# Two state space stages with reordered beginnings, their convolution copies one unit later, and 64 contraction rows for the scores of the second cross attention

## The diff under test

In both Mamba stages, at the beginning: the diagonal matrices for the third convolution block are made after the first copy of the in-projection and all others after the silu; the decays of units 0 and 1 come before the softplus inputs of blocks 2 and 3; the order of the three PSUM pairs is changed so that the first is free early. In the first stage the inversions of the deviations of sequences 1 to 3 move from before VectorE's convolutions to unit 4. In the second stage the rows of sequences 1 to 3 that come from DRAM land in other tiles than the B and C rows, and the queue waits for the first of them alone before it goes on. In the units: ScalarE copies a convolution out one unit after the one in which TensorE makes it, and the softplus exponential of 4 blocks is two of 2 blocks each, one unit earlier for the first. In the cross attention: rows 49 to 63 and 113 to 127 of keys and queries are zeroed by 8 DMAs, and from the second sequence on the scores contract 64 rows instead of 49.

```diff
-    m.a = [k.psum[:, 2 * i:2 * i + 2, :] for i in range(RING_A)]
+    m.a = [k.psum[:, 2 * i:2 * i + 2, :] for i in (2, 0, 1)]
...
 def mamba_home(m, b):
-    return m.row[:, b, 0, :, :].rearrange("p a (t c) -> p (a t) c", c=D)
+    place = m.row[:, 0, 0, :, :] if b == 0 else (m.sz, m.xc, m.dt)[b - 1][:, 4:6, :]
+    return place.rearrange("p a (t c) -> p (a t) c", c=D)
 def mamba_sp(k, m, sp):
     if m.rnd:
         for b in range(B):
             sp.dma_start(mamba_home(m, b), k.DR["m0res"][T * b:T * b + T, :].rearrange("(t p) c -> p t c", p=128)).then_inc(*m.home_in[b].up)
-        sp.wait_ge(*m.home(B - 1))
+        sp.wait_ge(*m.home(0))
...
@@ mamba_pe
         if g == 0:
-            if s:
-                pe.wait_ge(*m.gated(s - 1))
+            pe.wait_ge(*(m.gated(s - 1) if s else m.diag(1)))
...
@@ mamba_act
-    for j in range(12):
-        act.activation(m.dg[:, j, :], k.ident, ACT.Identity, scale=pv(k, L + "cw", 16)[:, 4 + j:5 + j])
+    cw = pv(k, L + "cw", 16)
+    mamba_item_act(k, m, act, "in", 0, 0)
+    for j in range(8, 12):
+        g = act.activation(m.dg[:, j, :], k.ident, ACT.Identity, scale=cw[:, 4 + j:5 + j])
+    g.then_inc(*m.diag.up)
+    for j in range(1, 4):
+        mamba_item_act(k, m, act, "in", 0, j)
+    mamba_silu_act(k, m, act, 0)
+    for j in range(8):
+        act.activation(m.dg[:, j, :], k.ident, ACT.Identity, scale=cw[:, 4 + j:5 + j])
     for j in range(4):
         g = act.activation(m.dg[:, 12 + j, :], k.ident, ACT.Identity, scale=pv(k, L + "D", 4)[:, j:j + 1])
     g.then_inc(*m.diag.up)
-    for j in range(4):
-        mamba_item_act(k, m, act, "in", 0, j)
-    if m.rnd == 0:
-        for j in range(1, B):
-            x_stats_act(k, act, 4 * m.rnd + j)
-        act.activation(m.t0[:, 4:NT], k.xmv[:, 4:NT, 1], ACT.Sqrt).then_inc(*m.dev.up)
-    mamba_silu_act(k, m, act, 0)
     mamba_item_act(k, m, act, "xp", 0, 0)
     mamba_item_act(k, m, act, "dt", 0, 0)
     mamba_soft_act(k, m, act, 0, 0, 0, 1)
-    for j in range(1, 4):
-        mamba_item_act(k, m, act, "dt", 0, j)
-    act.wait_ge(*m.drawn(LEAD - 1))
+    mamba_item_act(k, m, act, "dt", 0, 1)
     act.wait_ge(*m.a_neg(0))
     act.wait_ge(*m.zeros(1))
+    act.wait_ge(*m.drawn(mamba_use("in", 0, 3)))
     mamba_decay_act(k, m, act, 0)
+    act.wait_ge(*m.drawn(mamba_use("dt", 0, 1)))
     mamba_decay_act(k, m, act, 1)
+    for j in range(2, 4):
+        mamba_item_act(k, m, act, "dt", 0, j)
     mamba_soft_act(k, m, act, 0, 1, 1, 4)
     for i in range(PER * B):
         b, n = i // PER, i % PER
         if i + 2 < PER * B:
             mamba_decay_act(k, m, act, i + 2)
+        for item in mamba_items(i - 1) if i else []:
+            if item[0] == "conv":
+                mamba_item_act(k, m, act, *item)
         for item in mamba_items(i):
-            mamba_item_act(k, m, act, *item)
-        if m.rnd and i == 1:
+            if item[0] != "conv":
+                mamba_item_act(k, m, act, *item)
+        if i == 1:
             for j in range(1, B):
                 x_stats_act(k, act, 4 * m.rnd + j)
+            if m.rms:
+                act.activation(m.t0[:, 4:NT], k.xmv[:, 4:NT, 1], ACT.Sqrt).then_inc(*m.dev.up)
...
-        if n == 25 and b + 1 < B:
-            mamba_soft_exp_act(k, m, act, b + 1, 0, 4)
+        if n in (24, 25) and b + 1 < B:
+            mamba_soft_exp_act(k, m, act, b + 1, 2 * (n - 24), 2 * (n - 24) + 2)
         if n == 26 and b + 1 < B:
-            mamba_soft_log_act(k, m, act, b + 2, 0, 4)
+            mamba_soft_log_act(k, m, act, 3 * b + 5, 0, 4)
...
@@ mamba_dve
         for j in range(1, B):
             dve.wait_ge(*k.x_in[j](0))
             x_stats_dve(k, dve, j)
-        for j in range(1, B):
-            x_inverse_dve(k, dve, j)
-            dve.wait_ge(*k.inv_dev(j))
-        mamba_rms_dve(k, m, dve, 1, slice(4, NT))
-        mamba_shift_dve(k, m, dve)
     for ob in range(3):
         mamba_conv_dve(k, m, dve, ob)
...
-        if m.rnd and i == 4:
+        if i == 4:
             for j in range(1, B):
                 x_inverse_dve(k, dve, 4 * m.rnd + j)
             dve.wait_ge(*k.inv_dev(4 * m.rnd + B - 1))
+            if m.rms:
+                mamba_rms_dve(k, m, dve, 1, slice(4, NT))
             mamba_shift_dve(k, m, dve)
...
@@ x1_scores_pe
+    if b == 1 and u == 0:
+        pe.wait_ge(*m.padded(7))
+    rows = 64 if b else 49
     for i in range(2):
         lo = 64 * i
-        p = pe.matmul(ps[:, i, 0:W], kk[lo:lo + 49, g, 128 * kt:128 * kt + 128], q[lo:lo + 49, g, 128 * kt:T], start=True, stop=True)
+        p = pe.matmul(ps[:, i, 0:W], kk[lo:lo + rows, g, 128 * kt:128 * kt + 128], q[lo:lo + rows, g, 128 * kt:T], start=True, stop=True)
...
+def x1_padding_sp(k, m, sp):
+    sp.wait_ge(*m.none_in(0))
+    zeros = m.none[0:15, :].unsqueeze(1).to_broadcast([15, 16, T // 2])
+    for buf in (m.kk[1], m.q[1], m.kk[0], m.q[0]):
+        for i in range(2):
+            sp.dma_start(buf[64 * i + 49:64 * i + 64, :, :].rearrange("p g (a c) -> p (g a) c", a=2).bitcast(F32), zeros).then_inc(*m.padded.up)
@@ xattn1_sp
     x1_max_sp(k, m, sp, 0)
+    x1_padding_sp(k, m, sp)
```

More of the change, by code:

```diff
@@ L225, in mamba_make @@
     m.xc_in = c(L + "xc", 4 * B)
-    m.soft = c(L + "softplus_tail", 2 * B + 2)
+    m.soft = c(L + "softplus_tail", 4 + 3 * (B - 1))
     m.dt_in, m.u_in = c(L + "dt", 4 * B), c(L + "u", 4 * B)
@@ L233, in mamba_make @@
     m.met = c(L + "h_C_pool", MET[n])
-    m.diag = c(L + "diagonals", 1)
+    m.diag = c(L + "diagonals", 2)
     m.direct = c(L + "D_x", 4 * B)
@@ L393, in mamba_conv_pool @@
         pool.wait_ge(*m.drawn(mamba_use("in", b, 0)))
+        if m.rnd and b == 1:
+            pool.wait_ge(*m.home(2))
         if s >= SIX:
@@ L430, in mamba_pool @@
             if n == 28:
-                pool.wait_ge(*m.soft(2 * (b + 1) + 3))
+                pool.wait_ge(*m.soft(3 * b + 6))
             mamba_dt(k, m, pool, 4 * (b + 1) + n - 28)
@@ L540, in mamba_soft_act @@
     mamba_soft_exp_act(k, m, act, b, lo, hi)
-    mamba_soft_log_act(k, m, act, n, lo, hi)
+    mamba_soft_log_act(k, m, act, 2 * n, lo, hi)
 def mamba_soft_exp_act(k, m, act, b, lo, hi):
@@ L549, in mamba_soft_log_act @@
 def mamba_soft_log_act(k, m, act, n, lo, hi):
-    act.wait_ge(*m.soft(2 * n))
+    act.wait_ge(*m.soft(n))
     act.activation(m.tmp[:, lo:hi, :], m.tmp[:, lo:hi, :], ACT.Ln, bias=k.one).then_inc(*m.soft.up)
@@ L2595, in xattn1_make @@
     m.oT = al([128, 2, T], "oT")
+    m.none = al([16, T // 2], "zeros")
+    m.none_in, m.padded = c("x1zeros", 1), c("x1rows_padded", 8, 16)
     m.scr = k.dram("x1scr", [B - 2, 2, 2, 48, 8, T])
@@ L3058, in xattn1_pool @@
                        pattern=[[-1, 128]], channel_multiplier=1).then_inc(*m.mf_in.up)
+    pool.memset(m.none[:, :], 0.0).then_inc(*m.none_in.up)
     pool.memset(m.one8, 1.0).then_inc(*m.ones_in.up)
```

## The computation

```python
def _mamba(h, in_proj_w, conv_w, conv_b, x_proj_w, dt_proj_w, dt_proj_b, A_log, D, out_proj_w):
    xz = h @ in_proj_w.T                                  # 256 -> 1024
    x, z = jnp.split(xz, 2, axis=-1)
    xc = conv_b                                           # 4 taps along the sequence
    for k in range(D_CONV):
        xc = xc + xpad[:, k:k + L, :] * conv_w[:, k]
    xc = jax.nn.silu(xc)
    dt, Bm, Cm = jnp.split(xc @ x_proj_w.T, [DT_RANK, DT_RANK + D_STATE], axis=-1)
    dt = jax.nn.softplus(dt @ dt_proj_w.T + dt_proj_b)
    A = -jnp.exp(A_log)
    deltaA = jnp.exp(dt[..., None] * A)                   # 512 channels x 16 states
    deltaBu = (dt * xc)[..., None] * Bm[:, :, None, :]
    # h = deltaA * h + deltaBu along the sequence;  y = sum over states of h * C
    y = (y + D * xc) * jax.nn.silu(z)
    return y @ out_proj_w.T
# cross attention of layer 1: 16 heads of 16, softmax(q k^T / 4) v with a causal mask, over 512 positions
```

## Baseline

| what | value |
|---|---|
| median of 3 runs | 2821.45 us (2817.66 to 2832.27) |
| the profiled execution's own time | 2842.08 us |
| its span in the trace | 2840.3 us |
| PE, DVE, ACT, POOL busy | 86%, 74%, 53%, 36% of the span |
| granted TensorE clock, mean | 0.909 |
| chain that ended last, by engine | PE 42%, DVE 26%, ACT 12%, issue 8%, POOL 8% |

### One profiled run, no edit

How to read it: one execution, slowest core, us unless ns; L and a number is a source line. 1 busy time by engine, 2 the same in 40 slices (tenths; PEclk the granted TensorE clock), 3 DMA queues, 4 the chain that set the end, 5 groups by cost and what they waited for, 6 DMA issues and landing times.

```text
span 2840.3 us, 31738 instructions
## 1 busy us (share of the span) xinstructions
PE 2442.2 (86%) x10916; PEld 1587.7 (56%) x10916; DVE 2112.2 (74%) x3160; ACT 1494.1 (53%) x2616; POOL 1030.5 (36%) x749
## 2 busy tenths in 40 slices
PE   5989887688998899968995798897779998899998
PEld 2333432367777565747884234333334444799998
DVE  4899999799996465437894899999865553567776
ACT  5676574355664222325884765766314335367773
POOL 1989998200000000010221599988612135100004
PEclk8999998899999799978997899999878757899999
DMA  4032140580000000012331320303073131255653
GB/s 175 1 120 69 51 144 0 169 276 1 24 1 1 35 1 30 9 65 100 137 127 52 120 96 24 120 22 108 0 121 97 43 62 62 86 183 210 213 205 93
DMA packets 99562, 245.33 MB, mean 86 GB/s; under 512 B 9165, under 2 KB 63321, under 8 KB 92234
## 3 DMA queue, kind: packets, MB, share of 16 engines
q1 hardware_dynamic: 86490, 220.46, 23.7%
q0 software_dynamic: 5376, 14.70, 1.6%
q10 hardware_dynamic: 7536, 8.13, 1.1%
HBM read 187.96 MB, written 48.81 MB: 83 GB/s over the span
## 4 chain that ended last, share of the span: by engine, by line
PE 42%; DVE 26%; ACT 12%; issue 8%; POOL 8%; DMA 1%; SPq 1%; ACTq 1%; POOLq 1%; DVEq 0%
DVE psum L748 7%; PE psum L493 5%; PE psum L109 5%; PE psum L111 4%; PE psum L110 4%; POOL bu L368 4%; PE psum L116 3%; ACT WH L3325 3%; POOL ch L409 2%; ACT g L3472 2%; PE psum L1406 2%; DVE ch L763 2%; PE psum L1392 2%; PE psum L2777 2%; DVE ch L748 2%
## 5 line engine op out<-in xcount | busy, mean ns | idle before, releaser
L368 POOL TENSOR_TENSOR bu<-u,row 128x1024 f32<-128x1024 f32 x254 | 595.5, 2357 | 157.6 <-DMA row<-Ascr 54.5
L493 PE MATMUL psum<-ch,ident 128*128 128x512 f32 x1024 | 518.5, 640 | 120.4 <-DVE ch L763 63.9
L748 DVE TENSOR_TENSOR_SCAN psum<-psum,bu 128x1024 f32<-128x1024 f32 x210 | 479.9, 2285 | 36.2 <-ACT psum L585 35.0
L493 PEld LDWEIGHTS psum<-ch,ident 128*128 128x128 f32 x1024 | 193.5, 202 | 409.7 <-issue 174.0
L585 ACT ACTIVATE psum<-dt,A 128x511 f32<-128x511 f32 x512 | 332.2, 681 | 0.4
L763 DVE TENSOR_TENSOR ch<-psum,row 128x1024 f32<-128x1024 f32 x210 | 256.6, 1222 | 5.7
L3472 ACT ACTIVATE g<-psum,bias 128x256 f32<-128x256 f32 x248 | 101.1, 470 | 133.8 <-PE psum L111 129.7
L3294 POOL DMA_INDIRECT R<-m1res,gi x26 | 26.1, 1005 | 340.0 <-DMA m1res<-ob 323.8
L109 PE MATMUL psum<-WH,hs 128*128 128x256 f32 x496 | 145.3, 293 | 4.9 <-DVE hs L3552 2.2
L109 PE MATMUL psum<-xT,WH 128*128 128x256 f32 x496 | 142.4, 287 | 7.6 <-DVE xT L3515 7.6
L1760 POOL MEMSET ones<- 128x128 f32 x1 | 0.2, 204 | 407.1 <-ACTq L3617 407.1
(11 more groups left out here) (418 smaller groups left out, 6214.7 us busy)
## 6 DMA issues: line engine op xcount, KB each, us to landing
W<-in_m1W SPq DMA_DIRECT2D x24, 2052.0 KB, 8.7
row<-Ascr SPq DMA_DIRECT2D x64, 512.0 KB, 5.5
row<-Bscr SPq DMA_DIRECT2D x64, 512.0 KB, 5.5
m1buf<-zt SPq DMA_DIRECT2D x8, 2048.0 KB, 16.7
W<-in_m0W SPq DMA_DIRECT2D x16, 1024.0 KB, 5.4
m1res<-ob ACTq DMA_DIRECT2D x23, 256.0 KB, 5.2
m0buf<-zt SPq DMA_DIRECT2D x2, 2064.0 KB, 19.5
xe<-m0buf SPq DMA_DIRECT2D x8, 516.0 KB, 8.0
```

The lines of the kernel that those rows point to most:

```text
L368: e.tensor_tensor(m.bu[i % 3][:, :, :], u, m.row[:, g, 0, :, :], ALU.mult).then_inc(*m.fed.up)
L493: p = pe.matmul(m.y, k.ident, m.ch[i % RING_C][:, j, :], start=False, stop=g == UNITS - 1 and j == 1)
L748: dve.tensor_tensor_scan(to, flat, m.bu[i % 3][:, :, :].rearrange("p a n -> p (a n)"), 0.0, ALU.mult, ALU.add).then_inc(*m.scan.up)
```

## Measured

The edit hardly moved the run time (-0.39%).

The changed kernel takes 2812.65 us (median of 15 runs, 2809.59 to 2819.31) beside 2825.28 us (15 runs, 2817.66 to 2842.74) for the kernel before: a ratio of 0.9961, 95% interval 0.9947 to 0.9976, so 11 us less (7 to 15). 29.5 us were forecast.

What follows compares the result with a forecast made beforehand. It took a serial chain to bound the first Mamba beginning, VectorE the units, and TensorE at 1.2 GHz the cross attention. 8 + 6 + 13 + 3 = 30 us, so 2821.5 - 30 = 2792 us, range 2762 to 2815.

Steps and rivals of the forecast that it cites:

- the beginning of the first state space stage: First Mamba stage's start: x-projection 7 us earlier without the deviations, reordered decays about 1 us more; -8 us.
- that of the second: Second Mamba stage's start: freeing the queue, and the first in-projection copy ahead of the diagonals, give -6 us.
- 13 from the units: Mamba units, both stages: later convolution copies and the halved exponential cut VectorE's waits for decays; net -13 us.
- off the path: Cross attention: the 8 zeroing transfers were taken to be off the path, with no cost in the sum.
- The clock term: Cross attention: 64 rows save no work; whether TensorE's clock is granted more often is open; -3 us, mean of both cases.
- 33 us of VectorE's waits for ScalarE's decays: Mamba units: 16.6 us of waits read for one stage, as much again taken for the second; most of it removed.
- part would return: Mamba units: part of the removed 33 us comes back as waits for GpSimd's inputs, leaving -13 us.
- the step on the x-projection: First Mamba stage's start: convolutions begin once the deviations are gone, so the x-projection comes 7 us earlier.

## Review

### Why the kernel became 11 us faster where 29.5 us were forecast

The forecast was 8 us from the beginning of the first state space stage, 6 from that of the second, 13 from the units, 3 from the cross attention's clock, and nothing lost. The direction was right and the size was not. What the change brought is, by the traces, some 9 us at the beginnings of the two state space stages and 3 us in their units (8 us for both in the timed runs, 2 to 14), and 12 us from 64 rows in the cross attention, less 9 to 12 us that the zeroing cost. Two steps made most of the miss: the zeroing transfers, taken to be off the path, and the units, which gave 3 us of 13. The beginnings fell short by 5 us, and the rows gave some 9 more than the 3 forecast for the clock.

**The main cause of the miss: zeroing ahead of a load that was needed soon.** The forecast took the 8 zeroing transfers to be off the path. They took the issuing queue 17.8 us (6.43 and 11.39), and the context load of sequence 2 stood behind them in the same queue. It was issued 22.2 us after the maxima instead of 1.9, and TensorE stood 7.9 us until it landed; the first sequence of scores took 72.1 us instead of 63.8. With the zeroing moved behind that load, and nothing else changed, the kernel took 2800.5 us, 12 us less than 2812.7, a ratio of 0.9927 to the kernel before. On the kernel before, with the attention's part alone, the same move turned 0.9989 into 0.9957, 9 us by the two ratios. Each difference has a wide interval of its own (0 to 19 and 1 to 17 us), but all five traces with the zeroing ahead of the load have this wait (5.8 to 8.2 us), and none of the four others has it. What the move gave beyond the 8 us of the wait no run explains. The step that failed read the transfers by what waits for them (a wait one sequence later) and not by what stands behind them in the queue.

**The clock term was too small.** The forecast put -3 us, as a mean of a better and a worse clock. With the zeroing out of the way, 64 rows instead of 49 were worth 12 us on the kernel before (6 to 18), and on the changed kernel 16 us by the medians (2816.3 with 49 rows and no zeroing, 2800.5 with 64 rows; 12 by the ratios, 2 to 23). The median granted clock of these executions was 0.9145 and 0.923, and on the kernel before 0.915 and 0.9205. The rows change neither the columns nor the order of the matmuls, so the clock is the likely way by which they act, but the traces of single executions show it only in part. Sequences 1 to 3 of the scores took 190.5 and 190.7 us in the two traces with 64 rows and the zeroing moved, and 215.2, 196.4 and 195.7 us in the three with 49 rows. In one pair of these traces sequences 1 and 2 ran at 0.87 and 0.84 with 64 rows, and at 0.71 and 0.60 with 49; another trace with 49 rows ran at 0.89 and 0.73. Why the clock should rise with the rows no run shows. The two levels are 1.2 and 2.4 GHz in all traces. In one stretch of the kernel before TensorE shows 30.00 us busy of 30 at a granted clock of 0.50. The Trainium skill, "TensorE: Matmul & The Clock Gate", section "What's actually happening", says that the throttled state is the default and that activity releases it; in this stretch the trace does not agree, and the measurement decides. With the zeroing ahead, 64 rows kept only 4 us (2812.7 against 2816.6), which is not clear of the scatter.

**The units: gained at unit 22, given back at unit 25.** The forecast took 33 us of VectorE's waits for ScalarE's decays, over both stages, as mostly removable, and 13 as the net gain. Of the 16.6 us that it read for one stage, 3.7 lay in the first units. In the other units these waits fell only from 12.8 to 8.1 us a stage, 9.4 us in all, and VectorE's waits for TensorE rose from 7.4 to 10.3 us in the first stage and from 6.5 to 7.7 in the second. Copying a unit later did bring the next decays 1.3 us earlier at unit 22 of each hand-over (5.0 to 3.7 us between scans). But the gate of unit 24 stands where it stood, 14.1 us after the start of the scan of unit 21: it needs TensorE's sums, and TensorE, in order, has the x-projection of 3.63 us in front of them and dt matmuls of 1.12 us between them. Units 24 to 25 grew from 3.9 to 5.2 us, six times out of six. With GpSimd's product of unit 21 given to VectorE they took 4.7 us and TensorE had no gap left; with the exponential whole again they stayed at 5.2 us, so the halves are not the reason. From unit 10 to the last unit the first stage took 416.4 us before and 416.7 after, the second 416.4 and 413.3 (means of three traces with the old code and four with the new): 3 us in all. The forecast did say that part would return, but as waits for GpSimd, and not nearly so much.

**The beginnings: 9 us of 14.** Up to unit 10 the first stage gained 5.9 us and the second 3.5, by the same seven traces, where 8 and 6 were forecast. In the first stage the step on the x-projection was right: 7.6 us earlier (30.5 against 38.1 us), and the first scan ended 12.9 us earlier. The decays of units 0 and 1 were drawn forward, but ScalarE then has the dt copies and the rest of the softplus ahead of the decays of unit 2, so units 1 to 2 grew from 4.8 to 7.2 us. And the moved inversion of the deviations runs at unit 4 while GpSimd works: its three tensor operations on 128x12 took 1.20, 1.19 and 2.00 us instead of 0.18 each, and each ended within 0.03 us of the end of a GpSimd operation. The Trainium skill, "GPSIMD Engine Reference", section "1. Specifications", names SBUF interfaces shared with VectorE, with contention for VectorE instructions with two SBUF inputs or in a two-port mode. The trace agrees for the two operations with two inputs (1.20 and 2.00 us), and for the reciprocal between them, which has one and took 0.23 us, and 0.24 before. The third, of 1.19 us, also has only one input; whether it ran in a two-port mode no trace shows. In the second stage the rows reached GpSimd 5.2 us earlier, near the 6 forecast, but its first product waited for the scan of unit 2, which itself stood 3.7 us for its decays behind ScalarE's softplus of three blocks with two table loads of 1.28 us, and only 3.5 us were left there.

**What adds up.** The state space stages alone took 8 us off (2 to 14; by the traces 12), the attention's part alone 3 us (8 less to 2 more), together 11, as measured. With the zeroing moved the attention's part is worth 12, and 8 + 12 = 20 answers to the measured 21. The intervals are too wide for this agreement to show that the parts do not act on each other.

**What stays open.** With 49 rows the kernel took 2816.6 us with the zeroing and 2816.3 us without it. TensorE's wait stands in the trace there too (8.2 us), but not in the time; the intervals of the two ratios together allow anything from 6 us faster to 11 us slower with the zeroing. The median granted clock was higher with it (0.919 against 0.9145), which could pay for the wait, but why it was higher no run shows. Nor is the 6 us scatter of the first state space stage explained: 531.4, 525.9 and 531.7 us with one code. In the units, what holds back the part of ScalarE's decays that VectorE still waits for (8.1 us a stage) was not tried.

### What to carry to other kernels

A transfer is on the path if anything behind it in its queue is needed soon: price its time in the issuing queue, and put it behind the next load that an engine waits for. An engine's wait that is taken away buys only the distance to the next chain; look which engine the following gate or accumulation waits for, and whether its in-order queue has slack there, before the sum of the waits is counted as a gain. And where runs of one kernel differ by 1%, size the parts by stage over several traces of shared code, not by one pair.

### What the runs showed of the hardware that was not expected

- 64 contraction rows instead of 49, with the same columns, were worth 12 us of 2828 (6 to 18), the zeroing of the added rows included, with a higher granted clock over whole executions (medians 0.9205 and 0.915).
- Zeroing 240 KB with one transfer took the issuing queue 1.6 us (6.43 us for four) and 2.8 us (11.39 for four), where the context load of 512 KB took 0.43 us to issue; the load itself took 2.71 us to issue right behind them.
- VectorE operations on only 12 elements per partition took 1.20, 1.19 and 2.00 us beside a busy GpSimd, each until GpSimd's operation of the moment ended, and 0.18 us beside an idle one. A reciprocal of the same size took 0.23 us beside the busy GpSimd.
